# A transformer tower on one core: the attention probabilities turned by matrix products with the identity instead of transposes, with runs of dense products ahead of both attention loops

## The chip, the cores and the metric

The kernel runs on one core of one Trainium2 chip. The metric is the time on the device of one execution, in microseconds (us). The engines of the core have their own instruction streams and meet through semaphores: TensorE (PE in the profile, its weight loads are PEld), VectorE (DVE), ScalarE (ACT), GpSimd (POOL) and SyncE (SP), which issues most transfers. The profile also gives the clock that was granted to TensorE: 1.00 is 2.4 GHz, 0.50 is 1.2 GHz.

## The reference

Everything is float32. With x of 8 sequences of 512 tokens (N = 4096 rows) and a width of 64, the tower is

```python
h = _L0_tok_ref(x, token_W, pe)                       # embedding and positions
h = h + _L0_attn_ref(_layernorm(h), Wq, Wk)           # softmax(q k^T / 8) x, per sequence of 512
h = h + _L0_ffn_ref(_layernorm(h), ...)               # graph attention over 262144 edges gates 4 experts
h = h + _L1_attn_ref(_layernorm(h), ...)              # 8 heads over 32 hashed buckets, then an MLP
h = h + _L1_ffn_ref(_layernorm(h), ...)               # 8 experts, 2 per token
```

The two parts that the change touches are the attentions:

```python
# level 0: q, k from x; 512 x 512 scores per sequence
sim = jnp.einsum('bid,bjd->bij', q, k) * scale
attn = jax.nn.softmax(sim, axis=-1)
out = jnp.einsum('bij,bjd->bid', attn, x)
# level 1: 32 bucket means per sequence serve as keys and values, for 8 heads
attn = jnp.einsum('bhnd,bhmd->bhnm', q, k) * scale
attn = jax.nn.softmax(jnp.where(mask, attn, -max), axis=-1)
out = jnp.einsum('bhnm,bhmd->bnhd', attn, v)
```

## The kernel before

The 4096 rows are 32 tiles of 128 rows (T = 32), 4 tiles for each of the 8 sequences (S = 8, TB = 4). Each engine's program is written out by hand; the order of its instructions is the order of the code, and semaphores are the only coupling. There is no scheduler.

TensorE goes through these stages: the embedding; `turn(xn)`, which transposes the normalised rows into `xT` (32 transposes, copied out of the banks by ScalarE); the first attention, 32 iterations, one for each tile; a second `turn`; the graph stage with the edges (windows `turn_w`, `look_up`, `scatter_w` and `hist_products`); a mixture of 4 experts (`mlp`); the pooling of the hashed buckets; the second attention, called lsh in the code, again 32 iterations; and two more `mlp` stages. `warm_up(n)` issues n products of 512 bfloat16 columns of a constant into bank 7, whose result nobody reads; before the change it stood ahead of each `mlp` with n = 10.

One iteration of the first attention is, on TensorE: `att_y` (64 x 128 weights by 128 columns), `att_out` of the iteration before (4 products of 64 columns that accumulate), `att_scores` of the next iteration (512 columns over 64 rows), and `att_turn` (the 4 blocks of the 128 x 512 probabilities turned into bank 2 or 3). ScalarE copies `att_y`'s result (L1075), takes the exponential (L1085) once VectorE has the row maximum (L606, L607), and copies the turned probabilities out of the bank (L1088), on which `att_out` waits. Scores, probabilities and outputs have two buffers each, `a = it % 2`. Beside its part of the attention, VectorE sorts the edge keys for the graph stage in the same loop (L525, L526: one or two stages of the sort in every iteration); all of that sort but 3 stages must be done when the loop ends.

One iteration of the lsh loop has the same order with smaller parts: `lsh_q`, `lsh_out` (2 products of 64 columns), `lsh_scores` (256 columns over 64 rows), `lsh_turn` (2 blocks of 128 x 128). VectorE shifts the scores (L977 to L983) and normalises and adds the output of the iteration before (L990 to L1000); it has no sort here.

`mm` (L1193) is the helper of all plain products, so that most of TensorE's rows in the profile have this one line, and are told apart by their operands: `xT,yst` are the scores of the first attention, `xT,w_g` is `att_y`, `xn,spread` is `att_out` (the probabilities lie in the large buffer `spread`), `ident,spread` at L1252 is `att_turn`, `ident,arena` at L1488 is `lsh_turn`. `ident` is the 128 x 128 identity. A transpose is issued as one instruction and has one row; a float32 product has two rows (and two weight loads).

Of the kernel before, what the change touches and what calls it, by code (L numbers as in the profile page):

```python
# [26 lines left out]
P = 128  # L27
# [6 lines left out]
def tower_program(nc, seq, tok_w, pe_w, wq, wk, w_gat, att_src, att_dst, b_gat, ln_g, ln_b,  # L34
# [35 lines left out]
    with ExitStack() as ctx:  # L70
        def sb(name, shape, dt=F32):
            return ctx.enter_context(nc.sbuf_tensor(name, shape, dt))
# [3 lines left out]
        def sem(name):  # L76
            if name not in sems:
                sems[name] = ctx.enter_context(nc.semaphore(name))
            return sems[name]


        ident = sb("ident", [P, P])
# [85 lines left out]
        prob = big[:, 0:1024].rearrange("p (a n) -> p a n", a=2)  # L168
# [13 lines left out]
        score = arena[:, 1024:1536].rearrange("p (a n) -> p a n", a=2)  # L182
# [8 lines left out]
        hot_any = iota_lo[:, :, :].rearrange("p l g -> p (l g)")  # L191
# [21 lines left out]
        bank = [ctx.enter_context(nc.psum_tensor(f"bank{i}", [P, 512], F32)) for i in range(8)]  # L213
# [977 lines left out]
        def _(pe):  # L1191
            def mm(o, l, r, start=True, stop=True):
                return pe.matmul(o, l, r, start=start, stop=stop)  # L1193

            turned = [0]

            def turn(src, product=None):
# [21 lines left out]
            for k in range(N // 512):  # L1219
                if k >= 2:  # L1220
                    pe.wait_ge(sem("pos_turned"), k - 1)
                for j in range(4):
                    ins = pe.transpose(bank[4 + k % 2][0:S, j * P:(j + 1) * P], hg[:, 4 * k + j, 0:S], ident[:, :])
# [8 lines left out]
            for t in range(T):  # L1232
                o = bank[t // 8][:, t % 8 * D:(t % 8 + 1) * D]
                mm(o, onehot_tok[:, t * P:(t + 1) * P], w_tok[:, :], True, False)
                ins = mm(o, xT[0:S, t * P:(t + 1) * P], w_pe[:, :], False, True)
# [6 lines left out]
            def att_y(it, a, col):  # L1242
                mm(bank[6 + a][:, 0:P], w_g[:, :], xT[:, col]).then_inc(sem("y_psum"), 1)

            def att_scores(it, a, cols):
                pe.wait_ge(sem("y_ready"), it + 1)
                mm(bank[a][:, :], yst[:, a, :], xT[:, cols]).then_inc(sem("scores_ready"), 1)

            def att_turn(it, a):
                pe.wait_ge(sem("prob_ready"), it + 1)  # L1250
                for j in range(TB):
                    ins = pe.transpose(bank[2 + a][:, j * P:(j + 1) * P], prob[:, a, j * P:(j + 1) * P], ident[:, :])  # L1252
                ins.then_inc(sem("probT_psum"), 1)

            def att_out(it, a, tile0, first=False):
# [9 lines left out]
            def att_batch(b, start=False, end=False):  # L1265

                for q in range(TB):
                    a, it = q % 2, TB * b + q
                    more = not (end and q == TB - 1)
                    nb = b + (1 if q == TB - 1 else 0)  # L1270

                    att_y(it + 1, 1 - a, bass.ds((b * B + (q + 1) * P) if more else b * B, P))
                    if not (start and q == 0):
                        att_out(it - 1, 1 - a, (b if q else b - 1) * TB, start and q <= 2)
                    if more:
                        att_scores(it + 1, 1 - a, bass.ds(nb * B, B))
                    att_turn(it, a)

            att_y(0, 0, bass.ds(0, P))
            att_scores(0, 0, bass.ds(0, B))  # L1280
            att_batch(0, start=True)
# [26 lines left out]
            n = pe.value_load(n_cols[0:1, 0:1], min_val=0, max_val=EC)  # L1308
# [92 lines left out]
            pe.wait_ge(sem("same_copied"), 1)  # L1401
            mm(bank[7][:, P:P + T], same_t[:, :], fold[:, :]).then_inc(sem("edges_summed"), 1)

            def warm_up(n):

                for i in range(n):
                    mm(bank[7][:, :], hot_any[:, 0:P], hot_any[:, 0:512])

            def mlp(w1, w2, b2, n_steps, HB, name):

                nb = n_steps * HB
                total = nb * (N // CH)

                def up_pair(g):
                    for u in range(2):
                        c, s = divmod(g + u, nb)
                        half = slice(u * D, (u + 1) * D)
                        mm(bank[UP[(g + u) % 4]][:, :], w1[half, s * P:(s + 1) * P],
                           xT_2[half, c * CH:(c + 1) * CH]).then_inc(sem(f"{name}_hid_psum"), 1)

                def down(g):
                    c, s = divmod(g, nb)
                    e, k = divmod(s, HB)
                    o = bank[2 + e % 2]
                    if k == 0:

                        pe.wait_ge(sem(f"{name}_taken"), c * n_steps + e + 1)
                        pe.matmul(o[:, 0:TB * D].rearrange("p (t d) -> p t d", d=D), ones_b,  # L1428
                                  b2[:, e * D:(e + 1) * D].unsqueeze(1).broadcast_to([P, TB, D]),
                                  start=True, stop=False, skip_group_check=True)  # L1430
                    pe.wait_ge(sem(f"{name}_hid"), g + 1)
                    for t in range(TB):
                        ins = pe.matmul(o[:, t * D:(t + 1) * D], hid[:, g % 4, t * P:(t + 1) * P], w2[:, s, :],  # L1433
                                        start=False, stop=(k == HB - 1), skip_group_check=True)
                    if k == HB - 1:
                        ins.then_inc(sem(f"{name}_out"), 1)

                up_pair(0)
                for g in range(0, total, 2):
                    if g + 2 < total:  # L1440
                        up_pair(g + 2)
                    down(g)
                    down(g + 1)
# [3 lines left out]
            pe.wait_ge(sem("sums_taken"), 1)  # L1447
            pe.wait_ge(sem("gate_shifted"), 1)
            warm_up(10)
            mlp(w1_0[:, :, :].rearrange("p e h -> p (e h)"), w2_0, b_parts[:, 0:E0 * D],  # L1450
                E0, H0 // P, "moe0")
# [14 lines left out]
            for q in range(TB):  # L1466
                hb = hot_b[:, :, :, :].rearrange("p (s q) h i -> p q s (h i)", q=TB)[:, q]
                ins = mm(bank[3][:, 0:S * M].rearrange("p (s m) -> p s m", s=S), ones[:, :], hb, q == 0, q == TB - 1)
# [3 lines left out]
            for s in range(S):  # L1472
                ins = mm(bank[2][:, s * D:(s + 1) * D],
                         pooled[:, s].rearrange("p r m -> p (r m)"), w_kv[:, D:2 * D])
            ins.then_inc(sem("kv_psum"), 1)
            pe.wait_ge(sem("kv_ready"), 1)
            def lsh_q(it, a, cols):
                mm(bank[6 + a][:, 0:P], w_qq[:, :], xT[:, cols]).then_inc(sem("lq_psum"), 1)
# [6 lines left out]
            def lsh_turn(it, a):  # L1485
                pe.wait_ge(sem("lsh_exp"), it + 1)
                for j in range(2):
                    ins = pe.transpose(bank[2 + a][:, j * P:(j + 1) * P], score[:, a, j * P:(j + 1) * P], ident[:, :])  # L1488
                ins.then_inc(sem("lshT_psum"), 1)

            def lsh_out(it, a, b, first=False):
# [9 lines left out]
            def lsh_batch(b, start=False, end=False):  # L1501

                for q in range(TB):
                    a, it = q % 2, TB * b + q
                    more = not (end and q == TB - 1)
                    lsh_q(it + 1, 1 - a, bass.ds((b * B + (q + 1) * P) if more else b * B, P))
                    if not (start and q == 0):
                        lsh_out(it - 1, 1 - a, b if q else b - 1, start and q <= 2)
                    if more:
                        lsh_scores(it + 1, 1 - a, b + (1 if q == TB - 1 else 0))  # L1510
                    lsh_turn(it, a)
# [4 lines left out]
            for b in range(1, S - 1):  # L1516
# [4 lines left out]
            turn(x5)  # L1521
            loaded(pe, "fc_w_in")
            warm_up(10)
            mlp(w1_f, w2_f, b_parts[:, E0 * D:(E0 + 1) * D], 1, HF // P, "fc")
            pe.wait_ge(sem("xn_ready"), 3)
# [3 lines left out]
                .then_inc(sem("gate_logits"), 1)  # L1529
            pe.wait_ge(sem("gate_shifted"), 2)  # L1530
            warm_up(10)
            mlp(w1_1[:, :, :].rearrange("p e h -> p (e h)"), w2_1, b_parts[:, (E0 + 1) * D:NB2],
                E1, H1 // P, "moe1")
# [27 lines left out]
```

## Time and profile before

| | us |
|---|---|
| median of 3 runs | 1162.98 |
| the three runs | 1156.69, 1162.98, 1165.12 |
| the profiled execution, its own time | 1158.38 |
| its span from first to last instruction | 1156.2 |
| its mean granted TensorE clock | 0.724 |

Some 2 us of the execution lie outside the span. The times of all rows count from the span's start. An engine's busy time is the union of its instructions' spans; the end of a product in the trace is modelled, so that the distance between two starts says more than the length of one.

### The profile page before, as it was taken

To read this page: it belongs to the slowest core of one execution; us is meant where nothing else is said; L and a number is where in the kernel's file an instruction comes from. 1 tells how busy PE (TensorE), PEld (TensorE's weight loads), DVE (VectorE), ACT (ScalarE), POOL (GpSimd) and SP (SyncE) were. 2 spreads that over 40 slices of the span, in tenths; PEclk is the share of its full clock that TensorE was granted. 3 is DMA by queue.
4 is the path that set the end of the run, shared out by engine and by line. 5 is a ranking of instruction groups with operands and counts; after the bars stand their busy time and mean duration, and the time that the engine had idled before them with its cause. 6 is when DMAs were issued, how large, how long until landed. Compare 5 with 4: busy or idle time off the path is not lost.

```text
span 1156.2 us, 12667 instructions
## 1 busy us (share of the span) xinstructions
PE 910.3 (79%) x4723; PEld 639.4 (55%) x4726; DVE 734.7 (64%) x1361; ACT 369.8 (32%) x755; POOL 186.7 (16%) x242
## 2 busy tenths in 40 slices
PE   0778999996738888888739466799948459999997
PEld 0555666664627656566617345566625346777775
DVE  3979999999957878887665733566660452222222
ACT  0113322223344343334133320222234324443442
POOL 5100000000057777775000000000000000000000
PEclk9856555555557999989869755555558659999999
DMA  6200000000041101111000000000000000000001
GB/s 181 53 0 1 1 1 1 0 1 0 1 21 9 9 9 8 9 8 7 1 1 1 1 1 1 0 1 1 0 1 1 0 1 1 1 1 1 1 1 37
DMA packets 31790, 10.66 MB, mean 9 GB/s; under 512 B 27054, under 2 KB 31345, under 8 KB 31348
## 3 DMA queue, kind: packets, MB, share of 16 engines
q1 hardware_dynamic: 26612, 8.22, 3.5%
q0 software_dynamic: 5120, 1.65, 2.0%
q8 instruction: 38, 0.62, 0.2%
q14 instruction: 20, 0.16, 0.0%
HBM read 8.35 MB, written 1.51 MB: 9 GB/s over the span
## 4 chain that ended last, share of the span: by engine, by line
PE 72%; DVE 16%; ACT 8%; issue 2%; POOL 1%; DVEq 0%; POOLq 0%; ACTq 0%
PE bank L1193 41%; PE bank L1433 13%; PE bank L1367 7%; ACT spread L1112 4%; PE bank L1252 3%; PE bank L1204 2%; PE bank L1345 2%; PE bank L1428 2%; PE bank L1488 2%; DVE spread L834 1%; ACT spread L1116 1%; DVE tmp L470 1%; DVE stat L465 1%; DVE stat L474 1%; DVE xn L480 1%
## 5 line engine op out<-in xcount | busy, mean ns | idle before, releaser
L1433 PE MATMUL bank<-w,spread 128*128 128x64 f32 x1280 | 152.7, 271 | 2.1 <-ACT spread L1155 2.1
L1433 PEld LDWEIGHTS bank<-w,spread 128*128 128x128 f32 x1280 | 150.8, 192 | 2.5 <-ACT spread L1155 2.5
L920 DVE TENSOR_TENSOR mout<-bank,gate 128x256 f32<-128x256 f32 x96 | 40.7, 424 | 162.3 <-PE bank L1433 161.7
L1155 ACT ACTIVATE spread<-bank,b 128x512 f32<-128x512 f32 x160 | 101.1, 684 | 132.5 <-PE bank L1193 132.5
L405 POOL DMA_INDIRECT arena<-tab_src,e_idx x104 | 108.5, 1043 | 31.7 <-issue 31.7
L1193 PE MATMUL bank<-xT,w 64*128 64x512 f32 x320 | 89.8, 640 | 0.0
L525 DVE TENSOR_TENSOR arena<-arena 128x512 f32<-128x512 f32 (+1 forms) x121 | 89.4, 739 | 0.4
L526 DVE TENSOR_TENSOR arena<-arena 128x512 f32<-128x512 f32 (+1 forms) x121 | 89.5, 739 | 0.0
L1367 PE MATMUL bank<-spread 128*128 128x320 f32 (+12 forms) x320 | 83.2, 414 | 3.5 <-DVE spread L834 3.5
L1112 ACT ACTIVATE spread<-iota_free,hot_lo 128x128 f32<-128x128 f32 x160 | 49.0, 389 | 67.4 <-PE bank L1367 66.2
L1367 PEld LDWEIGHTS bank<-spread 128*128 128x128 f32 x320 | 57.4, 196 | 23.7 <-DVE spread L834 5.4
L1193 PE MATMUL bank<-xT,yst 64*128 64x512 f32 x64 | 64.4, 1107 | 0.7 <-ACT yst L1075 0.7
L1193 PE MATMUL bank<-xn,spread 128*128 128x64 f32 x256 | 63.0, 428 | 0.7 <-ACT spread L1088 0.7
L1345 PE MATMUL bank<-ident,spread 128*128 128x128 f32 x160 | 31.4, 330 | 40.0 <-ACT spread L1116 39.2
L405 POOL DMA_INDIRECT x<-tab_src,e_idx x56 | 58.2, 1040 | 24.5 <-issue 16.8
L1193 PEld LDWEIGHTS bank<-xn,spread 128*128 128x128 f32 x256 | 57.0, 328 | 9.1 <-ACT spread L1088 9.1
L1193 PE MATMUL bank<-dst_rows,tmp 128*128 128x128 f32 (+12 forms) x320 | 56.8, 351 | 0.0
L1088 ACT ACTIVATE spread<-bank 128x512 f32<-128x512 f32 x32 | 19.1, 598 | 114.7 <-PE bank L1252 114.7
L1193 PEld LDWEIGHTS bank<-dst_rows,tmp 128*128 128x128 f32 x320 | 55.4, 260 | 0.5 <-issue 0.5
L1204 PE MATMUL bank<-ident,xn 128*64 128x128 f32 x96 | 22.8, 403 | 37.1 <-DVE flags L1021 13.5
L834 DVE TENSOR_TENSOR spread<-bank,pairs 128x2560 f32<-128x2560 f32 (+12 forms) x20 | 50.8, 2541 | 0.7
L1204 PE MATMUL bank<-ident,x 128*64 128x128 f32 x64 | 16.4, 420 | 43.9 <-DVE flags L936 26.8
(308 smaller groups left out, 1462.7 us busy)
## 6 DMA issues: line engine op xcount, KB each, us to landing
spread<-in_x SPq DMA_DIRECT2D x1, 2048.0 KB
e_idx<-in_L_ffn_edge_index SPq DMA_DIRECT2D x1, 2048.0 KB, 11.4
arena<-tab_src,e_idx POOLq DMA_INDIRECT x104, 2.4
w<-in_L_ffn_W SPq DMA_DIRECT2D x3, 512.0 KB, 7.6
out_h<-h SPq DMA_DIRECT2D x1, 1024.0 KB, 6.2
x<-tab_src,e_idx POOLq DMA_INDIRECT x56, 2.4
w<-in_L_ffn_W SPq DMA_DIRECT2D x3, 128.0 KB, 8.7
tab_src<-src_rows SPq DMA_DIRECT2D x1, 320.0 KB, 7.6
```

The source lines that it names most:

```text
L405: pool.indirect_dma_start(out=src_w(c // G)[:, c % G, :], out_offset=None, in_=tab_src, in_offset=bass.IndirectOffsetOnAxis(ap=e_idx[:, 0, ...
L525: dve.tensor_tensor(y[:, :, r, :, 0, :], lo, hi, ops[0])
L526: ins = dve.tensor_tensor(y[:, :, r, :, 1, :], lo, hi, ops[1])
L834: dve.tensor_tensor(spread_w[a][:, 0:G * w * SC].rearrange("p (g w c) -> p g w c", g=G, w=w), hot_hi_w[:, r, :, 0:w].unsqueeze(3).broadcas ...
L920: dve.tensor_tensor(mo, part, g_, ALU.mult).then_inc(sem(f"{name}_taken"), 1)
L1112: ins = act.activation(hot_lo_w[:, r, j, :], iota_free[:, :], ACT.Square, bias=neg_lo[:, c:c + 1])
L1155: act.activation(hid[:, g % 4, :], bank[UP[g % 4]][:, :], ACT.Gelu, bias=b1[:, s:s + 1])\
L1193: return pe.matmul(o, l, r, start=start, stop=stop)
L1204: ins = pe.transpose(bank[k % 2][0:D, j * P:(j + 1) * P], src[:, 4 * k + j, :], ident[:, :])
L1345: ins = pe.transpose(bank[TURNED][:, j * P:(j + 1) * P], hot_lo_w[:, g % 3, 4 * h_ + j, :], ident[:, :])
L1367: ins = pe.matmul(summed(first, end), hot_lo_w[:, g % 3, j, :], spread_w[g % 2][:, j * n_:(j + 1) * n_], start=False, stop=False, skip_gro ...
L1433: ins = pe.matmul(o[:, t * D:(t + 1) * D], hid[:, g % 4, t * P:(t + 1) * P], w2[:, s, :], start=False, stop=(k == HB - 1), skip_group_chec ...
```

## The change

In `att_turn` and `lsh_turn` the transpose with the identity becomes a float32 product: the same blocks as weights, the same identity as the moving operand, the same place in the bank. The function `warm_up` moves up, so that it can be called earlier, and is called twice more: 12 products ahead of the first iteration of the first attention, and 24 products between the last product of the keys and values and the wait for `kv_ready`, ahead of the lsh loop. Nothing else is different; the other transposes (`turn`, `turn_w`) stay.

```diff
+            def warm_up(n):
+
+                for i in range(n):
+                    mm(bank[7][:, :], hot_any[:, 0:P], hot_any[:, 0:512])
+
             turned = [0]
...
             def att_turn(it, a):
                 pe.wait_ge(sem("prob_ready"), it + 1)
                 for j in range(TB):
-                    ins = pe.transpose(bank[2 + a][:, j * P:(j + 1) * P], prob[:, a, j * P:(j + 1) * P], ident[:, :])
+                    ins = mm(bank[2 + a][:, j * P:(j + 1) * P], prob[:, a, j * P:(j + 1) * P], ident[:, :])
                 ins.then_inc(sem("probT_psum"), 1)
...
+            warm_up(12)
             att_y(0, 0, bass.ds(0, P))
             att_scores(0, 0, bass.ds(0, B))
...
             ins.then_inc(sem("kv_psum"), 1)
+            warm_up(24)
             pe.wait_ge(sem("kv_ready"), 1)
...
             def lsh_turn(it, a):
                 pe.wait_ge(sem("lsh_exp"), it + 1)
                 for j in range(2):
-                    ins = pe.transpose(bank[2 + a][:, j * P:(j + 1) * P], score[:, a, j * P:(j + 1) * P], ident[:, :])
+                    ins = mm(bank[2 + a][:, j * P:(j + 1) * P], score[:, a, j * P:(j + 1) * P], ident[:, :])
                 ins.then_inc(sem("lshT_psum"), 1)
```

TensorE's order at the entry of the first attention, before the change (a row is one instruction of the code or a run of like ones; `x4` are the four blocks):

```order
L1204 MATMUL bank<-ident,xn 64x128 x32
L1193 MATMUL bank<-xT,w_g 128x128
L1193 MATMUL bank<-xT,yst 128x512
L1193 MATMUL bank<-xT,w_g 128x128
L1193 MATMUL bank<-xT,yst 128x512
L1252 MATMUL bank<-ident,spread 128x128 x4
```

and after it:

```order
L1209 MATMUL bank<-ident,xn 64x128 x32
L1193 MATMUL bank<-iota_lo 128x512 x12
L1193 MATMUL bank<-xT,w_g 128x128
L1193 MATMUL bank<-xT,yst 128x512
L1193 MATMUL bank<-xT,w_g 128x128
L1193 MATMUL bank<-xT,yst 128x512
L1193 MATMUL bank<-ident,spread 128x128 x4
```

The 12 products (`iota_lo`) stand behind the last transpose of `turn` and ahead of the first `att_y`; the four turned blocks keep their place and come through `mm`, which is why their line is now L1193.

TensorE's order at the entry of the lsh loop, before the change:

```order
L1193 MATMUL bank<-w_kv,spread 128x64 x8
L1193 MATMUL bank<-xT,w_qq 128x128
L1193 MATMUL bank<-spread,yst 128x256
L1193 MATMUL bank<-xT,w_qq 128x128
L1193 MATMUL bank<-spread,yst 128x256
L1488 MATMUL bank<-ident,arena 128x128 x2
```

and after it:

```order
L1193 MATMUL bank<-w_kv,spread 128x64 x8
L1193 MATMUL bank<-iota_lo 128x512 x24
L1193 MATMUL bank<-xT,w_qq 128x128
L1193 MATMUL bank<-spread,yst 128x256
L1193 MATMUL bank<-xT,w_qq 128x128
L1193 MATMUL bank<-spread,yst 128x256
L1193 MATMUL bank<-ident,arena 128x128 x2
```

Here 24 products stand between the last product of the values (`w_kv,spread`) and the first `lsh_q` (`xT,w_qq`), which is the one that waits for `kv_ready`.

## Rows read from the trace of the kernel before

**Rows 1.** The page: busy time by engine, and the granted clock in 40 slices.

```profile
PE 910.3 (79%) x4723; PEld 639.4 (55%) x4726; DVE 734.7 (64%) x1361; ACT 369.8 (32%) x755; POOL 186.7 (16%) x242
...
PEclk9856555555557999989869755555558659999999
```

**Rows 2.** Busy time by stretch: PE, PEld, DVE, ACT, POOL, PEclk, DMA, GB/s.

```profile
90.50:94.20 3.70, 3.70 (x19) 2.32 (x18) 3.67 (x7) 2.39 (x5) 0.00 (x0) 0.51 0.00 0
97.60:101.00 3.40, 2.35 (x6) 0.84 (x6) 3.33 (x8) 2.07 (x3) 0.00 (x0) 1.00 0.00 0
...
711.00:715.40 4.40, 4.40 (x27) 3.90 (x27) 0.00 (x0) 0.00 (x0) 0.00 (x0) 0.50 0.01 4
715.40:718.80 3.40, 0.81 (x4) 0.38 (x2) 2.48 (x3) 0.00 (x0) 0.00 (x0) 1.00 0.00 0
104.00:277.00 173.00, 173.00 (x490) 106.31 (x489) 165.19 (x320) 48.28 (x122) 0.00 (x0) 0.50 0.00 1
734.00:843.00 109.00, 108.50 (x310) 68.23 (x310) 69.23 (x215) 30.22 (x95) 0.00 (x0) 0.50 0.00 1
...
951.40:954.30 2.90, 2.90 (x7) 1.05 (x7) 1.98 (x6) 0.00 (x0) 0.00 (x0) 0.50 0.00 0
```

**Rows 3.** The chain that ended last, first attention: start us, us, what.

```profile
164.12 1.04 PE bank L1252 x4
165.16 4.66 PE bank L1193 x12
```

**Rows 4.** The same chain in the lsh loop.

```profile
798.17 0.62 PE bank L1488 x2
798.79 2.92 PE bank L1193 x8
```

**Rows 5.** PE in order of time, one iteration of the first attention: start us, us.

```profile
162.05 2.07 PE L1193 MATMUL bank<-xT,yst 64*128 64x512 f32 x2
164.05 1.11 PE L1252 MATMUL bank<-ident,spread 128*128 128x128 f32 x4
165.09 0.79 PE L1193 MATMUL bank<-xT,w_g 64*128 64x128 f32 x2
165.85 1.97 PE L1193 MATMUL bank<-xn,spread 128*128 128x64 f32 x8
```

**Rows 6.** PE in order of time: 128-column float32 products in the graph stage, clock 0.50.

```profile
371.72 2.51 PE L1193 MATMUL bank<-dst_rows,tmp 128*128 128x128 f32 x11
```

**Rows 7.** The same products, clock 1.00, and what follows them.

```profile
383.21 1.95 PE L1193 MATMUL bank<-dst_rows,tmp 128*128 128x128 f32 x16
385.00 0.60 PE L1345 MATMUL bank<-ident,spread 128*128 128x128 f32 x4
```

**Rows 8.** PE and DVE in order of time at the entry of the first attention.

```profile
89.59 5.06 PE L1204 MATMUL bank<-ident,xn 128*64 128x128 f32 x24 [11.44 <-DVE flags L591]
...
96.64 0.48 PE L1193 MATMUL bank<-xT,w_g 64*128 64x128 f32 x2 [0.68 <-ACT xT L1054]
...
99.57 0.69 DVE L606 TENSOR_REDUCE mx<-bank 128x1 f32<-128x512 f32 x1
```

**Rows 9.** PE and DVE in order of time at the entry of the lsh loop.

```profile
720.80 3.67 PE L1193 MATMUL bank<-w_kv,spread 64*128 64x64 f32 x16
...
729.44 0.06 DVE L971 MEMSET flags<- 128x1 f32 x1
```

**Rows 10.** Who waited for whom, 104 to 277 us: us in total, times, longest us.

```profile
DVE h L599 <- PE bank L1193: 2.2, 6, 0.6
DVE mx L606 <- PE bank L1193: 1.7, 4, 0.6
```

**Rows 11.** Who waited for whom, 734 to 843 us.

```profile
DVE arena L977 <- PE bank L1193: 18.6, 31, 0.7
DVE mout L996 <- PE bank L1193: 17.1, 30, 1.1
```

More of the change, by code:

```diff
@@ L1402, in _ @@
             mm(bank[7][:, P:P + T], same_t[:, :], fold[:, :]).then_inc(sem("edges_summed"), 1)
-            def warm_up(n):
-                for i in range(n):
-                    mm(bank[7][:, :], hot_any[:, 0:P], hot_any[:, 0:512])
             def mlp(w1, w2, b2, n_steps, HB, name):
```

## The prediction

> **What bounds the kernel now.** I read the page first. TensorE is the busiest engine (910.3 of 1156.2 us), and the row of its granted clock has two long troughs of 5, one over the first attention and one over the second [rows 1]. Then I cut the two loops out by stretch [rows 2]. From 104 to 277 us TensorE is busy for 173.0 of 173 us and from 734 to 843 us for 108.5 of 109, both at a clock of 0.50, which is the 1.2 GHz level. VectorE is busy for 165.19 of 173 us in the first and for 69.23 of 109 in the second. So both loops are bound by TensorE at the low clock, but in the first one VectorE, which sorts the edge keys there, is only a few us behind.
>
> The chain of work that ended last agrees: in both loops it is nothing but TensorE, iteration after iteration. One iteration of the first attention is 1.04 us of turning and 4.66 us of other products, 5.70 us together [rows 3]; one of the lsh loop is 0.62 and 2.92, 3.54 us [rows 4]. The reader should see that no copy of ScalarE and no step of VectorE stands in this chain. Whatever is added to TensorE's work in an iteration is therefore added to the time, 32 times in each loop, unless the clock changes.
>
> **The turned blocks, clock unchanged.** A transpose of a 128 x 128 block is one instruction (x4 for four blocks), a float32 product is two (x2 for one `att_y`, x8 for four products of `att_out`) [rows 5]. The trace has a float32 product of the very shape that the change issues, 128 rows by 128 columns with 128 weights: the look-ups of the graph stage. At a clock of 0.50, 11 of its instructions take 2.51 us [rows 6]. That is 0.228 each with the modelled tail of the last one in it, so the distance is a little less. I take 0.21, at which the eleven would be 2.31 us and the tail 0.2, and keep 0.228 as the upper end. At a clock of 1.00 sixteen of them start within 385.00 - 383.21 = 1.79 us, 0.112 each [rows 7], the half, so this is time that follows the clock.
>
> The product form adds one such instruction for each block. First attention: 4 x 0.21 = 0.84 us an iteration, 5.70 to 6.54, times 32 = **+26.9 us**. Lsh loop: 2 x 0.21 = 0.42, 3.54 to 3.96, times 32 = **+13.4 us**. Lower bound: if the second instruction of a pair cost only the full-clock 0.112, it would be +14.3 and +7.2; upper bound with 0.228, +29.2 and +14.6. I stay with 0.21, since the row at 0.50 is of the same shape and the same clock. Nothing hides it: ScalarE's copy (L1088, L1178) waits for the last of the turned blocks, `att_out` waits for the copy, and TensorE has only `att_y` in between, as now. Behind the loop come layer norm and the graph stage, which wait for the last `att_out`; the sort is no cover, as its remainder is done inside the loop and VectorE would only idle more.
>
> **The 12 products.** They stand where TensorE would start `att_y`, at 96.64 us [rows 8]. One costs 2.90 / 7 = 0.41 us at a clock of 0.50 in the stretch from 951.4 [rows 2], so about 0.21 at 1.00, and the clock is 1.00 there: it rose during the transposes of `turn`, and the stretch from 97.6 has 1.00 [rows 2]. 12 x 0.21 = 2.5 us. VectorE reads the first scores at 99.57, a little later than they are there, because it still sorts; that hides about 1 us. I take **+2 us** (bounds 1.5, and 4.9 if the clock were low).
>
> **The 24 products.** The values' products end at 720.80 + 3.67 = 724.47 us, and `kv_ready` comes at 729.50 [rows 9]: TensorE waits 5.0 us, which is the cover. The clock is low there; 24 x 0.41 = 9.8 us if it stays so, 4.9 overshoot. Such a run raised it after some 3 us at 951.4 to 954.3 [rows 2]; then 8 products at 0.41 and 16 at 0.21 take 6.7 us, 1.7 more than the cover. **+2 us** (bounds 0 and 5).
>
> **Whether the clock stays up.** This decides the sign. What the trace shows: (a) it rose in a run of transposes, 24 of them back to back from 89.59 us [rows 8], with TensorE busy for all of 90.5 to 94.2 [rows 2]; (b) it fell at the end of the stretch from 97.6 to 101.0, the first products of the attention, when TensorE was busy for 2.35 of 3.40 us waiting between them for copies, maxima and exponentials [rows 2]; (c) it rose again behind a run of full-size products that ends the stretch from 711, and was lost at once when TensorE had 0.81 us of work in the next 3.4 us [rows 2]; (d) in the 173 us of the first loop, always busy, it never rose. The products of (d) are mostly half filled: in 5.70 us, 2.76 go to the scores and `att_y` on 64 of the 128 rows, and 1.90 to 64-column products that load new weights each time [rows 5]. The change puts 0.84 us of full products beside these in the first loop (turning becomes 1.9 of 6.5 us) and 0.42 in the second (1.04 of 3.96). That is a richer mix, but most of it remains what it was. The start of each loop stays as (b): the first iterations wait for one another, so the full clock that the 12 and 24 products reach should be lost in the first iterations, as it was at 101.0. And at a full clock the work would halve: the first loop's 6.54 us would be 3.3 us of TensorE against some 5.4 us of VectorE (173 us less the 3.9 that it waited for TensorE [rows 10], by 32), so TensorE would idle for a third of the time. I forecast low clock in both loops.
>
> The Trainium skill, TensorE: Matmul & The Clock Gate, Part 4: PE-mode transpose, says that transposes don't engage the full clock, not counting as busy in the same way. The trace does not agree: (a) is a rise in transposes alone. By the rule the change would swap idle-looking work for work that counts, and the result would be that of the first rival; by the row it swaps cheap work that counts for dear work that counts.
>
> **The sum.** 1158.4 + 26.9 + 13.4 + 2 + 2 = 1202.7 us, against the profiled execution's own time. That execution is 4.6 us below the median of the three runs; I go half that way and say **1205 us**.
>
> **Rivals.** *Both loops run at the full clock* (the other side). The runs of dense products lift the clock and the dense turning keeps it. Then VectorE bounds both. In the first loop it waited 2.2 + 1.7 = 3.9 us for TensorE [rows 10], so no more than 4 us can be gained; in the lsh loop it waited 18.6 + 17.1 = 35.7 [rows 11], of which I take 33, TensorE's 3.96 / 2 = 1.98 us being below VectorE's (109 - 35.7) / 31 = 2.4. With the added runs at +4: 1158.4 - 4 - 33 + 4 = 1125, so 1127. With the first loop at VectorE's pace, it beats the kernel before from the point at which the lsh loop holds the clock for 0.3 of its iterations (13.4 x 0.7 against 33 x 0.3). For it: the mixture stages run at 1.00 behind just such runs. Against it: (b), and the idle time that the halved work leaves. 10%.
>
> *Only the lsh loop holds it*: 26.9 - 33 + 4 = -2, so 1158. It has no sort and shorter waits, but the poorer mix. 5%.
>
> *The first loop's clock comes and goes.* Its new dense piece, the turning of 1.9 us with a second or so of scores before it, may be enough at times: some iterations run at the full clock, then low again. The loop then costs between +2 (VectorE's pace) and +16 us, the lsh loop its full +13.4: 1158.4 + 9 + 13.4 + 4 = 1185, so 1187, from 1179 to 1196. For it: nothing in the trace has this mix, and the run ending the stretch from 711 was not long either. Against: (d). 25%.
>
> *The product costs less than two instructions, or the turned blocks are hidden:* about 1180 by the lower bounds. 4%.
>
> **How the numbers follow.** The forecast has 55% and reaches from 1196 to 1214 (bounds of the terms, and the runs' own 8 us of spread). The two middle cases reach down to 1177. From 1177 to 1214 lie some 82%. A change of 1% is about what a measurement of this kernel can tell from none: above 1174.6 is slower, below 1151.4 faster. Faster 0.12, within 1% 0.07, slower 0.81.
>
> **What would show it.** In the changed kernel the chain should still be TensorE alone in both loops, with iterations of 6.5 and 4.0 us; the turned blocks should have 8 and 4 instructions; the granted clock should be 0.50 in both from a few us after their entry. Wrong if the clock reads near 1.00 in the lsh loop, with iterations of some 2.5 us, and VectorE in the chain; or if it flickers in the first loop with iterations between 5.4 and 6.5. The stages between should keep their times, only shifted.

## The result and the profile after

| | us |
|---|---|
| before, median of 4 runs | 1163.78 (1156.69 to 1165.12) |
| after, median of 4 runs | 1213.87 (1208.26 to 1215.40) |
| ratio | 1.0435, 95% interval 1.038 to 1.0489 |
| the profiled executions | 1158.38 before, 1208.26 after |

The changed kernel is slower by 4.35%, some 50 us. The forecast was 1205 us, +42 on the median of then; its sum alone, against the profiled execution, was +44.3, and that distance came out at 49.9. The direction and the bound (TensorE at the low clock) were right. The term for the turned blocks was too small, and the new median lies at the very end of the range that I gave (1214).

The row of the granted clock in the page of the changed kernel, in slices of 30.2 us where they were 28.9, shows one 5 more over the first attention than before [rows 1]. The trough over the second has seven digits as before, one of them now a 6: the slice from 754 us, with the added run in it.

```profile
PEclk9756555555555998998869855655557758999999
```

The stretches (PE, PEld, DVE, ACT, POOL, PEclk, DMA, GB/s) answer to those of [rows 2]. Both loops are all TensorE, at 0.50; VectorE's busy time in the first is what it was, 166.09 against 165.19 us, in a loop that is 30 us longer:

```profile
104.00:307.00 203.00, 203.00 (x614) 139.41 (x614) 166.09 (x321) 47.51 (x124) 0.00 (x0) 0.50 0.00 0
770.00:893.00 123.00, 123.00 (x366) 86.27 (x365) 67.43 (x210) 29.34 (x93) 0.00 (x0) 0.50 0.00 1
757.00:761.40 4.40, 4.10 (x10) 1.54 (x11) 4.30 (x16) 0.00 (x0) 0.00 (x0) 0.50 0.00 0
761.40:765.00 3.60, 3.54 (x16) 1.47 (x14) 0.53 (x3) 0.00 (x0) 0.00 (x0) 0.98 0.00 0
99.30:102.70 3.40, 2.47 (x6) 0.96 (x6) 1.85 (x4) 1.94 (x4) 0.00 (x0) 1.00 0.02 5
```

The chain that ended last, once in each loop (start us, us, what), is TensorE alone:

```profile
189.19 27.49 PE bank L1193 x81
819.94 30.34 PE bank L1193 x88
```

TensorE was at the full clock behind both runs of dense products (1.00 in the stretch from 99.3, 0.98 in that from 761.4); the second run raised it, while ahead of the first attention it was up already, as before. In the first loop it was lost at 102.7, after a stretch in which TensorE waited for 0.9 of 3.4 us and had only 64-row products to do, and in the lsh loop between 768 and 769.

Where the time went is read from the layer norms of VectorE (L465), which stand at the ends of the stages. Before the change, start and length of those that open and close the first attention, and then the second with its pooling:

```profile
78.98 2.29 DVE L465 TENSOR_REDUCE stat<-h 128x32 f32<-128x2048 f32 x1
280.12 2.29 DVE L465 TENSOR_REDUCE stat<-h 128x32 f32<-128x2048 f32 x1
660.90 2.29 DVE L465 TENSOR_REDUCE stat<-xn 128x32 f32<-128x2048 f32 x1
845.60 2.29 DVE L465 TENSOR_REDUCE stat<-xn 128x32 f32<-128x2048 f32 x1
```

and after:

```profile
78.57 2.29 DVE L465 TENSOR_REDUCE stat<-h 128x32 f32<-128x2048 f32 x1
312.84 2.29 DVE L465 TENSOR_REDUCE stat<-h 128x32 f32<-128x2048 f32 x1
693.37 2.29 DVE L465 TENSOR_REDUCE stat<-xn 128x32 f32<-128x2048 f32 x1
896.53 2.29 DVE L465 TENSOR_REDUCE stat<-xn 128x32 f32<-128x2048 f32 x1
```

The first attention takes 234.27 us instead of 201.14, **+33.1**; the second with the pooling ahead of it 203.16 instead of 184.70, **+18.5**. All the rest together is 1.6 us shorter. 33.1 + 18.5 - 1.6 = 50.0, the difference of the spans.

One iteration of the first attention in the changed kernel, PE in order of time, answers to [rows 5]:

```profile
110.04 2.07 PE L1193 MATMUL bank<-ident,spread 128*128 128x128 f32 x8
112.04 0.79 PE L1193 MATMUL bank<-xT,w_g 64*128 64x128 f32 x2
112.80 1.97 PE L1193 MATMUL bank<-xn,spread 128*128 128x64 f32 x8
114.70 2.07 PE L1193 MATMUL bank<-xT,yst 64*128 64x512 f32 x2
116.70 2.07 PE L1193 MATMUL bank<-ident,spread 128*128 128x128 f32 x8
```

116.70 - 110.04 = 6.66 us. Turning takes 2.00 us from its start to that of the next product, where it took 1.04; the other three are unchanged to 0.01 us. The lsh loop:

```profile
870.03 1.22 PE L1193 MATMUL bank<-ident,arena 128*128 128x128 f32 x4
871.18 0.79 PE L1193 MATMUL bank<-xT,w_qq 64*128 64x128 f32 x2
...
872.95 1.22 PE L1193 MATMUL bank<-spread,yst 64*128 64x256 f32 x2
874.10 0.79 PE L1193 MATMUL bank<-ident,arena 128*128 128x128 f32 x2
```

4.07 us an iteration against 3.54, with 1.15 for the turning against 0.62. So the iterations grew by 0.96 and 0.53 us, where I had forecast 0.84 and 0.42. 32 x 0.96 = 30.7 and 32 x 0.53 = 17.0.

The entries, PE, answer to [rows 8] and [rows 9]. The trace has 11 and 23 of the 12 and 24 products:

```profile
96.27 2.54 PE L1193 MATMUL bank<-iota_lo 128*128 128x512 bf16 x11 [0.91 <-ACT xT L1054]
98.74 0.48 PE L1193 MATMUL bank<-xT,w_g 64*128 64x128 f32 x2
757.30 7.22 PE L1193 MATMUL bank<-iota_lo 128*128 128x512 bf16 x23 [0.33 <-issue]
764.45 0.48 PE L1193 MATMUL bank<-xT,w_qq 64*128 64x128 f32 x2
```

The flag for the lsh loop came at 761.94 + 0.06 = 762.0 us, so 24 products outlasted the cover by 2.4 us. The 12 products put off `att_y` from 96.64 [rows 8] to 98.74 in a stage that started 0.41 us earlier, by 2.5 us.

What of this reaches the loops is seen at the first turn of each. Before the change:

```profile
101.32 1.11 PE L1252 MATMUL bank<-ident,spread 128*128 128x128 f32 x4 [1.01 <-ACT spread L1085]
734.50 0.69 PE L1488 MATMUL bank<-ident,arena 128*128 128x128 f32 x2 [0.51 <-ACT arena L1175]
```

and after:

```profile
103.38 2.07 PE L1193 MATMUL bank<-ident,spread 128*128 128x128 f32 x8 [0.97 <-ACT spread L1085]
768.36 1.23 PE L1193 MATMUL bank<-ident,arena 128*128 128x128 f32 x4 [1.03 <-ACT arena L1175]
```

Counted from the layer norm that opens each stage, the first turn comes 24.81 instead of 22.34 us in, 2.5 later, and 74.99 instead of 73.60, only 1.4 later: in the lsh loop the first products at the full clock win back 1 us of the overshoot. 30.7 + 2.5 = 33.2 and 17.0 + 1.4 = 18.4, the growth of the two stages.

### The profile page after: what moved, and what is told of

It reads as the page before. It is cut to its first block, busy times and chain, and to the rows that moved or that the text cites. A ratio compares the mean times of both kernels' runs of the same rounds, so it can differ in the third digit from the quotient of the medians.

```text
span 1206.2 us, 13121 instructions
## 1 busy us (share of the span) xinstructions
PE 961.5 (80%) x4949; PEld 694.8 (58%) x4954; DVE 735.0 (61%) x1361; ACT 367.8 (30%) x755; POOL 187.7 (16%) x242
## 4 chain that ended last, share of the span: by engine, by line
PE 74%; DVE 15%; ACT 8%; issue 2%; POOL 1%; DVEq 0%; POOLq 0%; ACTq 0%
PE bank L1193 48%; PE bank L1434 13%; PE bank L1373 7%; ACT spread L1112 4%; PE bank L1209 2%; DVE spread L834 2%; PE bank L1429 2%; PE bank L1351 2%; DVE tmp L470 1%; DVE stat L465 1%; DVE stat L474 1%; ACT spread L1116 1%; DVE xn L480 1%; ACT xT L1054 1%; PE bank L1228 1%
## 5 line engine op out<-in xcount | busy, mean ns | idle before, releaser
L920 DVE TENSOR_TENSOR mout<-bank,gate 128x256 f32<-128x256 f32 x96 | 40.7, 424 | 161.9 <-PE bank L1434 161.4
L1193 PE MATMUL bank<-xT,w 64*128 64x512 f32 x320 | 89.8, 640 | 0.0
L1193 PEld LDWEIGHTS bank<-ident,spread 128*128 128x128 f32 x256 | 57.0, 327 | 46.9 <-issue 45.1
L1193 PE MATMUL bank<-ident,spread 128*128 128x128 f32 x256 | 66.3, 441 | 1.0 <-ACT spread L1085 1.0
L1193 PE MATMUL bank<-xT,yst 64*128 64x512 f32 x64 | 64.4, 1107 | 0.7 <-ACT yst L1075 0.7
L1193 PE MATMUL bank<-xn,spread 128*128 128x64 f32 x256 | 63.0, 428 | 0.7 <-ACT spread L1088 0.7
L1351 PE MATMUL bank<-ident,spread 128*128 128x128 f32 x160 | 30.9, 326 | 40.0 <-ACT spread L1116 39.3
L1193 PEld LDWEIGHTS bank<-xn,spread 128*128 128x128 f32 x256 | 57.0, 327 | 9.0 <-ACT spread L1088 9.0
L1193 PE MATMUL bank<-dst_rows,tmp 128*128 128x128 f32 (+12 forms) x320 | 54.5, 341 | 0.0
L1193 PEld LDWEIGHTS bank<-dst_rows,tmp 128*128 128x128 f32 x320 | 53.0, 250 | 0.5 <-issue 0.5
```

The costliest lines, as they stand in the source:

```text
L920: dve.tensor_tensor(mo, part, g_, ALU.mult).then_inc(sem(f"{name}_taken"), 1)
L1351: ins = pe.transpose(bank[TURNED][:, j * P:(j + 1) * P], hot_lo_w[:, g % 3, 4 * h_ + j, :], ident[:, :])
```

## The experiments

All ratios are to the kernel before, timed in the same rounds on the same chip; the last four runs are from another chip than the first eight. In the first four the two ingredients of the change are taken apart.

**Products without the runs.** The changed kernel with both added runs taken out:

```diff
-            warm_up(12)
...
-            warm_up(24)
```

> The change without its two runs of dense products: both attentions turned by products, nothing else. My theory (both loops are bound by TensorE at 1.2 GHz and every instruction added to an iteration is added to the time; the clock doesn't move): the iterations are those of the changed kernel, 6.66 and 4.07 us against 5.70 and 3.53, so 32 x 0.96 + 32 x 0.53 = +48 us on the kernel before, ratio near 1.041, and a granted clock of 0.50 in both loops. Rival (the runs of products are what costs, or they win back a part at the loops' entries): clearly below or above the changed kernel by more than 5 us.

Measured: 1205.97 us against 1159.44, ratio 1.039 (1.0363 to 1.0417), +45 us. Its iterations are those of the changed kernel (6.66 and 4.07 us). The turning is the cost.

**The runs without the products.** Both runs, and `pe.transpose` in both turns:

> The runs alone: transposes as before, 12 products ahead of the first attention and 24 ahead of the lsh loop. My theory: the clock is at 2.4 GHz at both entries and falls within the first iterations; the first loop starts 1.7 us late and the lsh loop 2.4 us late, a little comes back in the fast first iterations: +2 to +4 us on the kernel before, no difference that can be measured. Rival (the runs would hold the clock if the loop's work counted): the same here, but with transposes that don't count, so that only the products of the change could have held it; then the granted clock falls here and stays up for longer in the changed kernel, where it was seen to fall as well.

Measured: 1163.31 against 1159.44, ratio 1.0026 (1.0009 to 1.0043), +3.0 us. 45 + 3 is within the interval of the whole change (44 to 57 us). Its clock is 0.50 from 105 us and from 745 us on, so that with transposes too it is lost in the first iterations of both loops.

**The first attention alone** turned by products, no runs:

> Only the first attention is turned by products, no runs. My theory: 32 x 0.96 = +30.7 us, ratio near 1.026; the lsh loop keeps iterations of 3.53 us. Rival (VectorE's sort, which waited only 3.9 us for TensorE before, takes part of the cost): below +25 us.

Measured: 1192.66, ratio 1.0281 (1.0254 to 1.0309), +32.6 us (29.4 to 35.8). The sort took none of it that could be seen.

**Every transpose twice.** The kernel before, with

```diff
                 for j in range(TB):
-                    ins = pe.transpose(bank[2 + a][...], prob[...], ident[:, :])
+                    for _ in range(2):
+                        ins = pe.transpose(bank[2 + a][...], prob[...], ident[:, :])
```

and the same in `lsh_turn`.

> The kernel before, with each transpose of the probabilities issued twice into the same place (8 and 4 instructions an iteration, as many as the products have). It tells apart what the products' second instruction costs (0.21 us) and what else a product costs. My theory: the changed kernel's iterations are longer by 0.96 and 0.53 us, but 4 and 2 instructions at 0.213 are only 0.85 and 0.43; the other 0.11 us in each loop is the first product of a run, whose second weight load isn't hidden (0.37 us from its first to its second instruction). Doubled transposes have no such pair: iterations of 6.55 and 3.96 us, +41 us, 7 us less than the kernel with both turned by products. Rival (each instruction simply costs more in the loop than 0.213): the same +48 us as there.

Measured: 1199.87, ratio 1.0351 (1.0316 to 1.0385), +40.7 us; the interval overlaps that of the products without the runs, so the difference is read from the traces. Its iteration, PE in order of time:

```profile
166.46 1.97 PE L1253 MATMUL bank<-ident,spread 128*128 128x128 f32 x8
168.36 0.79 PE L1193 MATMUL bank<-xT,w_g 64*128 64x128 f32 x2
...
173.01 1.97 PE L1253 MATMUL bank<-ident,spread 128*128 128x128 f32 x8
```

Eight instructions again, but 168.36 - 166.46 = 1.90 us for them and 6.55 for the iteration, 0.10 to 0.11 less than with products. So the number of instructions explains 0.85 of the 0.96 us, as expected, and the rest belongs to the product form. One turn of each kernel, the changed one first (weight loads and products, ns min/median/max, first and last start):

```profile
L1193 PEld LDWEIGHTS bank<-ident,spread x8: 287/333/333, 123.4 to 124.8; 128*128 128x128 f32 x8
L1193 PE MATMUL bank<-ident,spread x8: 421/421/581, 123.4 to 125.0; 128*128 128x128 f32 x8
```

```profile
L1253 PEld LDWEIGHTS bank<-ident,spread x8: 180/230/231, 166.5 to 167.8; 128*128 128x128 f32 x8
L1253 PE MATMUL bank<-ident,spread x8: 421/422/473, 166.5 to 168.0; 128*128 128x128 f32 x8
```

In both the long instruction is the first of the turn, 581 ns with products and 473 with transposes, 0.11 us apart; the others take 421 or 422. Both have a weight load for each instruction, and the product's is the longer by 0.10 us (333 against 230). A second load that nothing hides would account for the difference by this; it was not tried by itself.

The other runs ask about the clock. `fill` issues short dense products into the bank of the coming turn, in columns that the turn then overwrites (first attention) or leaves alone (lsh loop); their results are unused.

```diff
+            def fill(n, a):
+                for i in range(n):
+                    mm(bank[2 + a][:, 256:512], hot_any[:, 0:P], hot_any[:, 0:256])
```

**Fillers in the lsh loop, transposes kept.** The kernel before with the run of 24, five fillers behind the first `lsh_q`, sixteen ahead of the first turn, and then two behind `lsh_q`, two behind `lsh_out` and two behind `lsh_scores` in every iteration:

> The kernel before with the run of 24 ahead of the lsh loop and, in every iteration of that loop, six short dense products (256 columns of bfloat16, results unused) at the three places where TensorE waits, more of them in the first iteration. Transposes stay. My theory: what kept the clock at 1.2 GHz is TensorE's waiting at the entry and the half-filled products after it, not that the turning is done by transposes. With the gaps filled the clock should stay at 1.00 and the loop run at VectorE's pace of 2.4 to 2.7 us an iteration: 32 x 0.9 = about -28 us, with +3 for the run: -25 us, ratio near 0.978. Rival (transposes don't count, and the clock needs products in their place): the clock falls to 0.50 all the same, the fillers cost 6 x 0.11 to 0.21 us an iteration, +30 us or more.

Measured: 1130.98 against 1157.88, ratio 0.9767 (0.9731 to 0.9802), -27 us. The chain that ended last, 2.52 us an iteration, and the stretch:

```profile
773.90 0.22 PE bank L1494 x2
774.12 2.30 PE bank L1193 x14
```

```profile
735.00:815.00 80.00, 79.36 (x511) 52.81 (x508) 69.65 (x219) 33.63 (x95) 0.00 (x0) 1.00 0.00 1
```

Six more products an iteration, and a faster loop: the clock is 1.00 in all of this stretch. That the turning is done by transposes is no obstacle.

**The same fillers as transposes:**

```diff
-                    mm(bank[2 + a][:, 256:512], hot_any[:, 0:P], hot_any[:, 0:256])
+                    pe.transpose(bank[2 + a][:, 256:384], ones[:, :], ident[:, :])
```

> As the kernel with the fillers in the lsh loop, but each filler is a transpose of a 128 x 128 float32 block (0.11 us at the full clock, as long as the filler product). If transposes count for the clock as products do, it stays at 1.00 and the time is that of the kernel with filler products, about -25 us. If they count for nothing, the clock falls to 0.50 in the first iterations and the loop pays 6 x 0.21 us an iteration more, about +40 us. My theory says the first, since the clock rose in transposes alone ahead of the first attention; a value between is possible if they count less.

Measured: 1134.40, ratio 0.98 (0.9759 to 0.9841), -23 us; the intervals of this and the last overlap. Its iteration is 2.62 us.

```profile
735.00:810.00 75.00, 75.00 (x464) 53.04 (x465) 63.27 (x196) 31.54 (x87) 0.00 (x0) 1.00 0.01 1
```

Fillers that are only transposes hold the full clock as well. In the kernel before, TensorE went from idle into transposes alone [rows 8], at 0.51 up to 94.2 us [rows 2], and then:

```profile
94.20:97.60 3.40, 2.19 (x15) 1.32 (x14) 3.33 (x6) 2.45 (x5) 0.00 (x0) 1.00 0.00 0
```

The Trainium skill's rule that transposes don't engage the full clock (TensorE: Matmul & The Clock Gate, Part 4: PE-mode transpose) isn't what this chip did with float32 transposes, here or there; the measurement decides.

**The same filler products, turned by products:**

> As the kernel with filler products in the lsh loop, but with the turning of the lsh loop done by products (the first attention keeps its transposes). My theory: at the full clock the second instructions cost 2 x 0.11 us of TensorE, which is no longer the bound: the same as with transposes within 5 us, about -24 us. Rival: products in place of transposes help the clock, and it is clearly faster; or TensorE's 2.7 us an iteration become the bound, and it is slower by up to 10 us.

Measured: 1136.82, ratio 0.9813 (0.978 to 0.9845), -21 us: some 6 us worse than with transposes, at the same clock of 1.00. The intervals just touch; no run of one falls among those of the other (1135.87 to 1138.42 against 1128.79 to 1133.43), and the iteration is 2.75 us against 2.52. This is the rival that I gave, TensorE as the bound, and not my theory. Where the clock is held anyway, product turning only adds to TensorE's work.

**Fillers at the entry alone**, in the first four iterations of the lsh loop, which is turned by products; the first attention as before the change:

> The changed lsh loop (products, run of 24) with fillers only in its first four iterations; the first attention as before. It tells the entry from the steady loop. If only the waiting at the entry loses the clock, the denser turning holds it from then on and the loop runs at some 2.5 us an iteration, about -25 us. If the steady loop loses it by itself, the clock falls some iterations after the fillers end and the loop goes on at 4.07 us: about +17 us less what the first ten iterations win, +10 to +17 us. My theory says the second.

Measured: 1155.56 against 1157.88, ratio 0.998 (0.995 to 1.0011), no difference; its runs spread from 1150.84 to 1167.07. I had expected +10 to +17. The stretches of its profile, and its chain without fillers:

```profile
745.00:760.00 15.00, 14.65 (x78) 10.27 (x77) 13.83 (x44) 6.44 (x19) 0.00 (x0) 1.00 0.00 1
760.00:773.00 13.00, 12.65 (x67) 8.84 (x66) 12.07 (x39) 6.29 (x18) 0.00 (x0) 1.00 0.01 2
773.00:860.00 87.00, 70.06 (x214) 49.07 (x214) 52.28 (x132) 22.01 (x59) 0.00 (x0) 0.50 0.00 0
```

```profile
757.51 0.39 ACT arena L1178
...
757.95 1.94 PE bank L1193 x10
```

The last filler runs at about 745 us; the clock held until 773, through more than ten iterations of 2.40 us with nothing but the loop's own work, and then fell and didn't come back. So the steady loop with products does hold the clock for a while. That part of my theory was too strong: the unfilled entry loses it at once, and the steady loop loses it in time. What set the moment at 773 stays open. At the full clock this loop is bound neither by VectorE nor by TensorE alone: ScalarE's copy of the turned blocks (L1178) stands in the chain of each iteration.

**The same entry, with transposes:**

> The lsh loop with transposes, the run of 24 and the fillers in its first four iterations alone. Against the same kernel with products it tells whether denser turning holds the clock at all. That one held it from 728.9 to 773.2 us, some ten iterations beyond its last filler, and ended even with the kernel before. If products help to hold it (what the change may have been after), the transposes lose it sooner, within two or three iterations of the last filler, and the loop then runs at 3.53 us: about -1 us against the kernel before, with the clock at 0.50 from about 745 us. If products and transposes count alike for the clock, it is held as long as with products and the loop is 32 x 0.53 us cheaper in the part at the low clock: about -12 us.

Measured: 1155.82 against 1158.90, ratio 0.997 (0.9953 to 0.9987), -3 us.

```profile
749.50:750.50 1.00, 0.94 (x6) 0.56 (x5) 0.93 (x4) 0.47 (x2) 0.00 (x0) 1.00 0.00 0
750.50:751.00 0.50, 0.50 (x3) 0.50 (x3) 0.47 (x2) 0.19 (x1) 0.00 (x0) 0.50 0.00 0
```

With transposes the clock was lost at 750.5, some 5 us behind the last filler at 745. In these two traces, of two chips, the denser turning holds the clock longer. It wins nothing by it, since its iterations at 1.2 GHz cost 4.07 us instead of 3.54, and the two kernels end even. Of the two outcomes that I had written down the trace shows the first, and the time agrees (-1.5 to -5.4 us, where the other asked for -12). The lengths of the hold are from one profile each, but the mean clock of the ten runs of each kernel points the same way: 0.733 to 0.749 with products, 0.727 to 0.735 with transposes.

**Four fillers an iteration instead of six** (one, one and two), transposes kept:

> Four fillers in each lsh iteration instead of six, transposes kept. With six, TensorE was the bound at 2.52 us an iteration; two fewer take 0.21 us off it, and VectorE's 2.4 us become the bound: 32 x 0.1 = another -3 us, about -30 us on the kernel before. Rival: four don't hold the clock throughout, and it is slower than with six, by up to 30 us in some executions.

Measured: 1125.86 against 1158.90, ratio 0.9705 (0.9676 to 0.9734), **-33 us**, the lowest median of the study; with six fillers it was -27, on the other chip, in iterations of 2.52 us. Who waited in its loop, 735 to 808 us (us, times, longest), and then its chain and one instruction of VectorE in two iterations:

```profile
DVE mout L996 <- PE bank L1193: 1.4, 1, 1.4
DVE arena L977 <- PE bank L1193: 0.2, 1, 0.2
```

```profile
772.36 0.22 PE bank L1494 x2
772.58 2.19 PE bank L1193 x12
```

```profile
774.49 0.42 DVE L977 TENSOR_TENSOR arena<-bank,spread 128x256 f32<-128x256 f32 x1
...
776.90 0.42 DVE L977 TENSOR_TENSOR arena<-bank,spread 128x256 f32<-128x256 f32 x1
```

VectorE, which waited 35.7 us for TensorE before [rows 11], waits 1.6. An iteration is 2.41 us for both engines: TensorE's chain has no gap, and VectorE's instructions follow one another with gaps of 0.04 us at most. The loop has reached VectorE's pace, and the 33 us that I gave the lsh loop in the first rival are there.

**The first attention held too**, ten fillers an iteration and the run of 12:

> As the kernel with four fillers in the lsh loop, and the first attention treated in the same way: run of 12, ten fillers an iteration, transposes. It tests what I gave as the ceiling of the first loop: VectorE, which sorts, waited only 3.9 us for TensorE. If the clock holds, the first loop wins 4 us at most and pays 1.7 for the later start: -2 us on the kernel with four fillers. If it doesn't hold, ten fillers at 0.21 us cost up to 32 x 2.1 = 67 us.

Measured: 1128.55, ratio 0.9728 (0.9697 to 0.9759); with four fillers in the lsh loop alone it was 0.9705. The clock is up for most of the loop, and nothing is won. The stretch, and the chain from 180 to 200 us by line:

```profile
105.00:275.00 170.00, 157.32 (x810) 97.70 (x808) 163.29 (x318) 46.81 (x122) 0.00 (x0) 0.84 0.00 1
```

```profile
by line: DVE arena L525 41.5%; DVE arena L526 36.5%; DVE mx L606 13.6%; issue 3.8%; DVE h L599 2.8%; DVE mx L597 2.6%; DVE mx L607 0.8%
```

VectorE with its sort is busy for 163.29 of 170 us there and is now the whole chain. The higher clock, at 0.84 on average, is worth nothing in this loop.

**A run of 16 instead of 24** ahead of the lsh loop, four fillers:

> Four fillers, with 16 products ahead of the lsh loop instead of 24. TensorE waits 5.0 us there before the change, and 24 products outlast that by 2.4 us. With 16 the loop starts 1.7 us sooner: -2 us on the kernel with four fillers and 24. Rival: in some executions the clock hasn't risen when the run ends, and iterations at the low clock cost more than that.

Measured: 1127.01, ratio 0.9709 (0.9675 to 0.9743): the same. The 1.7 us could not be seen.

## Where the prediction held, and the term that it mis-sized

- *Both loops are bound by TensorE at the low clock, and what is added to an iteration is added to the time*: right. The chain is TensorE alone, the first four runs add up, and the sort gave no cover.
- *A product has one instruction more than a transpose, at 0.21 us*: right as far as it goes (doubled transposes: 6.55 us, I had 6.54). **The step that failed is the size of this term, the turned blocks.** I took a float32 product's cost from the middle of a long run [rows 6], and every turn is a short run of its own, whose first instruction is 0.11 us longer with products than with transposes, 32 times in each loop: 7 us. Measured, the terms are 0.96 and 0.53 us an iteration, 30.7 and 17.0 us, where I had 0.84 and 0.42, 26.9 and 13.4. A hint was in my hands: the two instructions of `att_y`, again 128 columns, take 0.76 us from start to next start [rows 5], not 0.42, and I read them only as products on 64 rows. My upper bound, 0.228 for each instruction (29.2 and 14.6), did not contain what was measured.
- *The runs cost 2 us each*: the sum of 4 is what was measured, 2.5 and 1.4 at the first turns, and 3.0 us together when timed alone. The reasons were off both ways: nothing of the 12 products was hidden behind VectorE's sort, where I had taken 1 us, and the lsh loop's first products at the full clock, which I had not counted, won back 1 us.
- *The sum*: 30.7 + 17.0 + 2.5 + 1.4 = 51.6, less 1.6 us by which the other stages are shorter, is the 50.0 by which the span grew. I forecast 44.3. That I added only half the distance between the profiled execution and the median moved the forecast too; the changed kernel's profiled execution again was the fastest of its four, 5.6 us below their median.
- *The clock is lost in the first iterations of both loops*: right, at 102.7 us in the first and by 770 in the second. My second reason, that the halved work would leave TensorE idle and lose the clock, was too strong for the lsh loop with products, which held it for 28 us once its entry was filled. In its working, 173 less 3.9 us by 32 is 5.3 and not 5.4, and the 173 us hold 30.4 iterations of 5.70 and not 32; VectorE's pace by that is about 5.6 us. The forecast doesn't hang on it.
- *The rivals*: the full clock was worth what I gave for it in the lsh loop (33 us), and nothing in the first. But the change didn't get there, and the first loop's clock never came and went in it. With fillers in the loop it did (0.84 on average).
- *Transposes count for the clock*: shown, by a rise in the kernel before and by a loop held with fillers that were transposes only, which without them lost the clock.

## What to carry to other kernels

When a loop is bound by TensorE at the low clock, denser forms of its own work cost their full time at that clock, in every iteration, and need not bring the higher clock. What held it here were products whose results nobody reads, in the waits of every iteration and from the entry on, with the work left in its cheapest form: -33 us instead of +50. A run ahead of the loop alone did not hold it, nor did fillers in the first four iterations. Ask first what the next engine's pace is, since in a loop where VectorE is 4 us behind the full clock buys nothing. And take a short run's cost from a short run.

## What the runs showed of the hardware

- At 1.2 GHz a 128 x 128 float32 transpose is one instruction of 0.21 us and a product two. A turn of four products takes 2.00 us to the next start, of four transposes 1.04, of eight transposes 1.90; a product's weight load took 333 ns in the trace and a transpose's 230.
- Float32 transposes alone raised the clock at 94.2 us of the kernel before, and as the only fillers held it at 1.00 from 735 to 810 us.
- The lsh loop, with its clock held by fillers, is faster with more work in it: 2.41 and 2.52 us an iteration with four and six extra products, at 2.4 GHz, against 3.54 without at 1.2.
- The first loop of the kernel before, with TensorE busy for 173.0 of 173 us, stayed at 1.2 GHz for all of it [rows 2].
- In the lsh loop at the full clock, product turning kept the clock for 28 us after the last filler and transposes for about 5, one profile each, on two chips.
